# Low parts of the first two layers' weights: from VectorE to GpSimd, at five guard jobs

## The diff under test

`EARLY_LO` names the guard job at which each of the five pieces has its low part taken. Before, VectorE took the first two behind the maxima of guard 12, the third behind guard 21, and the last two behind the weighing of job 62. After, GpSimd takes all five in its own order of the job list, at guard jobs 10, 14, 22, 30 and 38, each behind a fill; VectorE takes none of them.

```diff
-EARLY_HI, EARLY_LO = (4, 5, 19, 27, 35), (12, 12, 21)
+EARLY_HI, EARLY_LO = (4, 5, 19, 27, 35), (10, 14, 22, 30, 38)
...
 # Few.pool
                                                 ALU.subtract).then_inc(self.s["q_lo"], 1)
+                    if what == "guard":
+                        split_lo(nc.gpsimd, pool, [k for k, at in enumerate(EARLY_LO) if at == i])
...
 # Few.vector
                                                     ALU.max, negate=True).then_inc(self.s["g_max"], 1)
-                        split_lo(nc.vector, dve, [k for k, at in enumerate(EARLY_LO) if at == i])
...
                                                        ALU.mult).then_inc(self.s["s_prob"], 1)
-                        if i == UNITS * JOBS - 2:
-                            split_lo(nc.vector, dve, range(3, len(early)))
```

## The program it belongs to

```python
s_scores = einsum('bhsd,bhskd->bhsk', Q, K[:, :, idx]) * scale
attention = einsum('bhsk,bhskd->bhsd', softmax(s_scores), V[:, :, idx]) @ Wo.T + bo
x = x + relu(attention @ w1 + b1) @ w2 + b2          # Wo, w1, w2: the first two layers' weights
h = gelu(x @ fc1.T + fc1_b, approximate=False)
c = concat([h @ fc2.T + fc2_b, h @ experts_w[indices].T + experts_b[indices]])
logits = c @ router_w.T                               # top 2 of 8 experts for each row
x = x + sum((c @ expert_weights[e] + prob[e]) * weight[e] for e in top2)
```

## The kernel as it stood

| what | value |
|---|---|
| median of three runs | 500.1 us |
| the profiled execution's own time | 499.46 us |
| its span in the trace | 497.5 us |
| busy, whole span: TensorE / VectorE / ScalarE / GpSimd | 93% / 78% / 52% / 18% |
| VectorE busy, 60 to 80 / 80 to 100 / 100 to 120 / 120 to 140 us | 18.94 / 20.00 / 19.16 / 18.50 of 20 us |
| TensorE busy in the same stretches | 18.51 / 18.52 / 18.91 / 18.91 of 20 us |
| weighing, line 817, x64 | mean 1265 ns |
| maxima, line 809, x116 | mean 682 ns |
| low part of a weight piece, line 1607, VectorE, 128x1024 | median 1217 ns |
| low part of query rows, line 437, GpSimd, 128x256, x16 | 722 / 742 / 1482 ns (least, median, most) |
| low part of the attention's output, line 1899, GpSimd, 128x1024, x4 | mean 2655 ns |
| granted TensorE clock, 40 to 240 us | 1.00 of full speed |

### Its profile

How to read it: one execution, slowest core, us unless ns; L and a number is a source line. 1 busy time by engine, 2 the same in 40 slices (tenths; PEclk the granted TensorE clock), 3 DMA queues, 4 the chain that set the end, 5 groups by cost and what they waited for, 6 DMA issues and landing times.

```text
span 497.5 us, 7683 instructions
## 1 busy us (share of the span) xinstructions
PE 461.4 (93%) x2511; PEld 319.3 (64%) x2511; DVE 386.4 (78%) x760; ACT 261.0 (52%) x513; POOL 91.2 (18%) x96
## 2 busy tenths in 40 slices
PE   6999889999999999889999999999999999988990
PEld 3545554455554545347888888888888877977870
DVE  7998899999899999785884787478745885634377
ACT  4025597778879676855462635263525432535300
POOL 1003101001111112000100016101610061365620
PEclk9999999999999999999999999999999999999996
DMA  7700020999300000021322201110101014344258
GB/s 232 208 1 0 2 84 15 371 329 327 100 1 1 1 2 0 1 83 57 85 43 84 86 0 65 58 49 2 54 32 43 1 65 140 116 150 151 96 192 268
DMA packets 23840, 44.74 MB, mean 90 GB/s; under 512 B 7938, under 2 KB 17794, under 8 KB 23522
## 3 DMA queue, kind: packets, MB, share of 16 engines
q1 hardware_dynamic: 21154, 36.93, 23.8%
q0 software_dynamic: 2640, 7.24, 4.1%
HBM read 34.76 MB, written 23.00 MB: 116 GB/s over the span
## 4 chain that ended last, share of the span: by engine, by line
PE 65%; DVE 21%; issue 5%; ACT 4%; DMA 2%; POOL 2%; another core or an unknown queue 1%; SPq 1%; DVEq 0%; ACTq 0%; POOLq 0%
DVE few_Qa L809 8%; PE psG L1694 5%; PE psG L1696 5%; PE psG L1695 5%; PE psO L594 4%; PE psS L1694 4%; PE psS L1696 4%; PE psS L1695 4%; DVE Pr L817 4%; PE psS L581 4%; PE psG L564 3%; PE psO L485 3%; PE psG L566 2%; PE psO L1694 2%; PE psO L1695 2%
## 5 line engine op out<-in xcount | busy, mean ns | idle before, releaser
L729 ACT ACTIVATE Pr<-psS 128x512 f32<-128x512 f32 x128 | 69.9, 602 | 33.2 <-PE psS L581 32.7
L817 DVE SCALAR_TENSOR_TENSOR Pr<-Pr,few_W 128x1024 f32<-128x1024 f32 x64 | 80.6, 1265 | 2.2 <-ACT Pr L729 2.1
L809 DVE TENSOR_REDUCE few_Qa<-psG 128x2 fp32r<-128x512 f32 x116 | 74.3, 682 | 5.6 <-PE psG L566 5.3
L564 PE MATMUL psG<-few_KG,QG 128*128 128x512 f32 x116 | 53.0, 501 | 3.1 <-DVE few_Qa L809 3.0
L581 PE MATMUL psS<-few_QAT,few_KP 128*128 128x512 f32 x128 | 48.1, 451 | 4.4 <-ACT Pr L729 2.9
L1945 DVE TENSOR_TENSOR hT_lo<-V,hT_hi 128x512 fp32r<-128x512 f32 x64 | 44.3, 693 | 2.2
L566 PE MATMUL psG<-Mneg,few_identb 128*128 128x512 bf16 x116 | 45.2, 390 | 0.0
L1943 DVE CAST hT_hi<-V 128x512 fp32r<-128x512 f32 x64 | 27.2, 424 | 19.8 <-ACT V L1880 12.7
L437 POOL TENSOR_TENSOR few_Qa<-Qn,few_Qa 128x256 fp32r<-128x256 f32 x16 | 16.4, 1025 | 124.9 <-ACT few_Qa L671 124.9
L581 PEld LDWEIGHTS psS<-few_QAT,few_KP 128*128 128x128 f32 x128 | 20.6, 190 | 26.7 <-issue 19.9
L1927 POOL DMA_INDIRECT expert_results<-block_out,block_rows x31 | 30.1, 972 | 33.9 <-ACT block_out L1861 25.3
(11 more groups left out here) (312 smaller groups left out, 1163.1 us busy)
## 6 DMA issues: line engine op xcount, KB each, us to landing
expert_rows<-blank_dram SPq DMA_DIRECT2D x8, 1548.0 KB, 23.3
block_rows<-expert_rows SPq DMA_DIRECT2D x31, 129.0 KB, 2.2
back<-expert_results SPq DMA_DIRECT2D x6, 512.0 KB, 6.4
staged<-w_dram SPq DMA_DIRECT2D x4, 512.0 KB, 4.6
x1T<-xT_dram SPq DMA_DIRECT2D x4, 512.0 KB, 4.0
staged<-ew_dram SPq DMA_DIRECT2D x4, 512.0 KB, 3.3
out_dram<-attT SPq DMA_DIRECT2D x6, 256.0 KB, 2.6
few_idxb<-entries_by_query SPq DMA_DIRECT2D x8, 128.0 KB, 5.2
```

The source lines that it names most:

```text
L564: nc.tensor.matmul(o, QG[:, (u // 2) % 2, st * P:st * P + P], self.KG[:, u % 2, 2 * p:2 * p + 2, :], start=True, stop=False)
L729: nc.scalar.activation(Pr[:, i % JOBS, 512 * f:512 * f + 512], psS[:, f, :], ACT.Exp, scale=SCALE).then_inc(self.s["s_exp"], 1)
L809: nc.vector.tensor_reduce(self.Qa[:, f % SLOTS, st, 2 * p:2 * p + 2, 48], self.guard_bank(i)[0][:, p, :].rearrange("p (h t) -> p h t", h=2 ...
L817: nc.vector.scalar_tensor_tensor(pr, pr, FMAX, self.W[:, r, :], ALU.min, ALU.mult).then_inc(self.s["s_prob"], 1)
```

## Expected

The prediction took attention as bound by nearly full VectorE and TensorE, the chain of waits running over VectorE for most of 60 to 103 us. 500.1 - 2.3 + 3.5 = 501.3 us, 8 times in 10 between 499.2 and 503.2 us.

## Timing with the edit

The edit cost 0.75% of the run time.

| | before | after |
|---|---|---|
| median, first chip (10 runs each) | 499.93 us | 503.58 us |
| ratio, with 95% interval | | 1.0075 (1.0056 to 1.0093) |
| the profiled execution's own time / its span | 499.46 / 497.5 us | 502.14 / 499.7 us |
| weighing, sum of 64 | 80.6 us | 86.0 us |
| fill 16 in attention begins at | 181.43 us | 181.90 us |

The kernel became slower by 0.75%, 3.7 us. One of the ten runs after the change took 513.16 us, in a slower state, and the ratio leaves it out. In the two profiled executions the spans differ by 2.2 us, and all of that is there by 241.4 us.

What follows compares the result with a forecast made beforehand.

Steps and rivals of the forecast that it cites:

- VectorE is nearly full, so a microsecond there counts almost whole: In attention, VectorE and TensorE busy 19 of 20 us; waits run over VectorE for most of 60 to 103 us.
- weighing and GpSimd's subtraction exclude each other, maxima run beside it: In attention, the subtraction needs 2.4 us alone, maxima last 1.28 us; each full piece holds the next weighing 1.1 to 1.9 us.
- four stalls of 1.5 us, 6 us in all: Four full pieces near 65, 85, 107 and 129 us each stall VectorE's weighing; Wo costs nothing.
- of these, 3.5 us count, against 2.3 us that the removed low parts give: Stalls count 2.5 us near 65 and 85 us, 1.0 us near 107 and 129 us; removal gives 2.3 of 2.8 us.
- The two at 109 and 131 us: Stalls forecast near 107 and 129 us, where the chain runs over TensorE and ScalarE: less than half counts, 1.0 us.
- 0.7 us had been counted: Gain at 217 us from removed low parts of 1.53 us; the reciprocal behind needs transposes ending at 218.8 us.
- The sum: Whole kernel: 500.1 us, less 2.3 us for removed low parts, plus 3.5 us for stalls, gives 501.3 us.
- such a wait can vanish: Opposite case: stalls fall into VectorE's waits, as at 191.7 us; half vanish, removed 2.8 us count whole, giving 499.0 us.

## Afterwards

### Why the prediction had the right side and the wrong size

**The main cause.** The prediction said 501.3 us, 8 times in 10 between 499.2 and 503.2; measured were 503.58 us against 499.93. Most of the loss isn't in what was moved. It is in one GpSimd subtraction that the diff doesn't touch, the low part of the attention's first output at 190 us. Before the change, a weighing on VectorE began 0.05 us ahead of it; afterwards the weighing came 0.31 us behind it, took 3.16 us in place of 1.21, and TensorE stood 2.27 us for the maxima behind it in place of 0.34. With the old order forced there, and all five low parts still on GpSimd, the kernel was 0.16% over the one before (interval -0.07 to +0.39%), where the change as it stands cost 0.75% (0.56 to 0.93%), and 0.84% (0.49 to 1.20%) when it was run again. With the new order forced into the kernel before, and nothing else of the change, the loss was 0.86% (0.59 to 1.14%).

**Step: VectorE is nearly full, so a microsecond there counts almost whole.** Only in part. With the second piece's low part put ahead of the first weighing, a stall of 1.63 us at 66 us fell away, and attention became 0.85 us shorter from its fourth to its last fill. TensorE was as full: VectorE, freed of the stall, waited 0.64 us for a guard matmul at 71 us.

**Step: weighing and GpSimd's subtraction exclude each other, maxima run beside it.** Right. Four weighings were held up by 1.63, 1.68, 0.99 and 1.19 us until the subtraction ended, while pairs of maxima kept 1.28 us. The Trainium skill, "SBUF — State Buffer", section "SBUF: two separate sides", says that VectorE and GpSimd share a pair of ports as an exclusive lock, that the one which starts first keeps it for the whole instruction, and that a VectorE operation with two inputs in SBUF needs it. The trace agrees: weighing has two such inputs and was held up (2.84 us in place of 1.21 at 66 us), the maxima read one tile in PSUM and were not.

**Step: four stalls of 1.5 us, 6 us in all.** Right: 5.5 us.

**Step: of these, 3.5 us count, against 2.3 us that the removed low parts give.** Too much, the later stalls above all. The two at 109 and 131 us were to cost 1.0 us; between 95 and 182 us the lag behind the kernel before grew by 0.14 us, as the stalls took the place of waits for TensorE. By 182 us the exchange had cost 0.6 us net (the lag went from -0.14 us at 56 us to +0.47 us), and the end of attention gave some 0.5 us back, for which 0.7 us had been counted. So in the traces the moved work alone comes to about nothing; in the runs, with the old order forced at 190 us, it is 0.16%, or 0.8 us (-0.4 to 2.0). The sum had 1.2 us for it, which the runs don't rule out.

**The step that failed: the sum stopped at what the change moves.** It gave no term to the subtraction at 190 us, which the change leaves alone. The prediction had that subtraction in its rows, at 189.41 us, with the weighing behind it at 191.69 us, and used the two to price the moved pieces. It took the weighing that waited there, harmlessly, as evidence that such a wait can vanish. It didn't ask why this subtraction took 3.39 us when 2.4 us was its own time: it had itself waited for another weighing, at 189.36 us, which the prediction's rows leave out. That weighing had started first by 0.05 us, and a further 0.36 us by which VectorE fell behind turned the order. The missing term is 0.36 us for the gap described next and 1.9 us for the weighing.

**What made VectorE late.** A gap of 0.46 us between a reciprocal and the product that needs it, 0.11 us before. It was there in all four traces with fewer instructions on VectorE and in none of the others; the same four have one more gap of that length, near 348 us, that the others lack. With a memset of one column in place of each of the five removed instructions it was gone, in the one trace taken, and the weighing was first again by 0.05 us. So it hangs on the place in VectorE's program, not on the lag. What happens at that place isn't shown. The Trainium skill, "Runtime: NRT & Kernel Launch", section "Instruction fetch mechanics", says that each engine streams its program in blocks and that the cost of crossing into the next is mostly hidden; no run here ties the gap to that.

**What stays open.** The traces explain 2.2 us of 3.7. When the changed kernel was traced a second time, TensorE's granted clock fell from 2.4 to 1.2 GHz right behind its stand of 2.28 us, and between the last fill and 243 us the kernel lost 1.5 us more than in the first trace, which had no fall there. Falls of the clock are a candidate for the rest, and the granted clocks of the single executions point to them. Averaged over an execution, the clock was 0.977 to 0.983 of full speed in 10 of 27 with the subtraction first (the changed kernel, and the kernel before with the order turned; the run of 513.16 us is left out), and 0.984 to 0.994 in all 74 of the other kernels on the second and third chip. The second time that the changed kernel was run, its mean was 0.0034 under that of the kernel before beside it; with the order turned it was 0.0060 under. As a rough estimate, these shares of 502 us are 1.7 and 3.0 us, where the traces leave 2.0 and 1.9 us unexplained. But with the old order forced and the second piece put ahead of the first weighing, the mean was 0.0023 lower and the time was the same within 0.24%. Nor does a fall need the long stand: that kernel's trace, and the one with the memsets, have a fall near 215 to 222 us, behind waits of TensorE of about 0.6 us that other traces have without one, and five of the seven traces have falls between 420 and 485 us. So falls of the clock stay a candidate for the rest of the loss and are not shown. The time with VectorE's instruction count kept (0.50% over, 0.21 to 0.79%) doesn't decide how much of the loss the gap alone explains.

### What to carry to other kernels

When work goes to an engine that excludes another, price not only the new meetings but list the meetings that are already there, with the distance between the two starts: one that is decided by a tenth of a microsecond can turn under any change ahead of it. If the order matters, fix it with a wait: putting the subtraction just behind a weighing took the loss from about 0.8% to 0.16%. And put such work where the other engine does what it doesn't exclude: the low part of Wo among the maxima cost nothing, and a second piece moved there took a stall of 1.63 us away.

### What the runs showed of the hardware

The same subtraction of 128x1024 on GpSimd, meeting the same two instructions of VectorE, held TensorE up by 0.34 us or by 2.3 to 2.9 us, by which of them went first; in the kernel before, the weighing was ahead by no more than 0.05 us. A weighing that was held up ended about 1.08 us after the subtraction had ended. Taking low parts out of VectorE's program at 62 to 85 us widened a gap by 0.35 us at 188 us, between two instructions that the change doesn't touch. And TensorE's clock fell to half behind a stand of 2.28 us in one execution and stayed at full speed behind one of 2.27 us in another of the same kernel; near 215 and 219 us it fell in two traces behind waits of about 0.6 us.
